# The last pair's token shift: by transfers, or by a product with a shift matrix

**Profile.** How to read it: one execution, slowest core, us unless ns; L and a number is a source line. 1 busy time by engine, 2 the same in 40 slices (tenths; PEclk the granted TensorE clock), 3 DMA queues, 4 the chain that set the end, 5 groups by cost and what they waited for, 6 DMA issues and landing times. The chain is left out here.

```text
span 392.2 us, 9619 instructions; the slowest of 8 cores (387.4 to 392.2 us)
## 1 busy us (share of the span) xinstructions
PE 344.3 (88%) x3128; PEld 264.7 (67%) x3128; DVE 268.3 (68%) x748; ACT 290.8 (74%) x814; POOL 230.6 (59%) x300
## 2 busy tenths in 40 slices
PE   6485999999999999969587988999999999987745
PEld 6354666777777777747355767788787878776635
DVE  3286576666666666662579899898989888875131
ACT  2377788888888888874147879898999999897521
POOL 1069454474564544553768898778697879682110
PEclk9699899999999999999988999999999999999688
DMA  6695400000000060000031111120202111301020
GB/s 169 118 200 121 109 2 3 1 2 2 1 2 1 4 188 7 3 0 3 14 89 34 29 28 29 38 46 14 53 20 51 26 29 36 69 3 29 0 53 15
DMA packets 24809, 16.06 MB, mean 41 GB/s; under 512 B 13676, under 2 KB 21944, under 8 KB 24760
## 3 DMA queue, kind: packets, MB, share of 16 engines
q1 hardware_dynamic: 24008, 14.83, 16.0%
q10 hardware_dynamic: 752, 0.62, 1.0%
HBM read 9.13 MB, written 0.55 MB: 25 GB/s over the span
## 5 line engine op out<-in xcount | busy, mean ns | idle before, releaser
L339 POOL TENSOR_SCALAR f_causal_L<-f_causal_L,rinv 128x128 f32<-128x128 f32 (+3 forms) x128 | 65.3, 534 | 60.5 <-DVE rinv L572 60.5
L425 ACT ACTIVATE f_causal_L<-f_causal_L,nmax 128x256 f32<-128x256 f32 (+3 forms) x128 | 71.2, 559 | 18.9 <-DVE nmax L558 18.9
L558 DVE CUSTOM_DVE_ANT_0 f_causal_L<-bank,f_rows 128x256 f32<-128x256 f32 (+3 forms) x128 | 58.3, 480 | 19.1 <-PE bank L685 19.0
L1222 ACT ACTIVATE f_L<-bank,f_nmax,f_rn 128x128 f32<-128x128 f32 x128 | 56.9, 471 | 0.7 <-DVE f_nmax L1411 0.6
L1082 POOL TENSOR_TENSOR f_causal_L<-f_rows 128x256 f32<-128x256 f32 x64 | 52.0, 834 | 5.8 <-DVE f_rows L1336 5.0
L707 PE MATMUL bank<-ident,f_causal_L 128*128 128x128 f32 x320 | 46.9, 280 | 6.2 <-DVE PT L235 3.4
L1102 POOL TENSOR_TENSOR f_rn<-f_ssq,f_mhalf 128x16 f32<-128x16 f32 x16 | 46.6, 2914 | 8.5 <-issue 7.9
L707 PEld LDWEIGHTS bank<-ident,f_causal_L 128*128 128x128 f32 x320 | 37.4, 143 | 16.9 <-issue 7.6
L729 PE MATMUL bank<-PT,v 128*64 128x512 f32 (+3 forms) x256 | 38.0, 439 | 0.4 <-DVE f_acc L597 0.4
L235 ACT ACTIVATE PT<-bank 128x512 f32<-128x512 f32 x48 | 28.3, 590 | 5.1 <-PE bank L707 5.0
L729 PEld LDWEIGHTS bank<-PT,v 128*64 128x64 f32 x256 | 15.8, 136 | 20.9 <-issue 20.0
(11 more groups left out here) (166 smaller groups left out, 933.7 us busy)
## 6 DMA issues: line engine op xcount, KB each, us to landing
f_causal_L<-f_causal_L SPq DMA_DIRECT2D x28, 128.0 KB, 2.3
f_rows<-bias_rows SPq DMA_DIRECT2D x3, 512.0 KB, 14.2
f_w_raw<-in_L_ffn_wqkv SPq DMA_DIRECT2D x1, 768.0 KB, 5.2
f_rows<-in_L_ffn_wqkv SPq DMA_DIRECT2D x1, 768.0 KB, 7.5
f_w<-in_L_ffn_w SPq DMA_DIRECT2D x2, 341.0 KB
f_acc<-in_L_attn_x SPq DMA_DIRECT2D x2, 256.0 KB, 10.4
f_causal_L<-in_L_attn_Wv SPq DMA_DIRECT2D x2, 256.0 KB, 8.3
f_rows<-bias_rows ACTq DMA_DIRECT2D x2, 256.0 KB, 10.3
```

Of the source, the lines that this page charges most:

```text
L339: nc.gpsimd.tensor_scalar(t, t, rinv[:, h % RING, a, i:i + 1], 1.0, ALU.mult, ALU.mult).then_inc(s_N, 1)
L425: nc.scalar.activation(t, t, ACT.Exp, bias=nmax[:, ep % RING, a, i:i + 1], scale=-1.0, accum_out=rsum[:, ep % RING, a, i:i + 1]).then_inc( ...
L558: nc.vector.tensor_tensor_reduce(out=L[:, p % RING, a, LOFF[i]:LOFF[i] + (i + 1) * P], in0=ps_s[a][i], in1=bias_tab[:, 2 * p + a, T - (i + ...
L1222: nc.scalar.activation(L[:, r, a, k, :], ps_s[a][:, k * P:k * P + P], ACT.Exp, bias=nmax[:, r, a, k:k + 1], scale=rn[:, r, 2 * k + a:2 * k ...
```

**Starting point.**

| | before |
|---|---|
| time, median of 3 runs (lowest, highest) | 393.9 us (393.07, 394.45) |
| the profiled execution | 393.95 us |
| its span on the slowest core, core 0 | 392.2 us |
| spans of the 8 cores | 387.4 to 392.2 us |
| TensorE busy | 344.3 us (88%) |
| VectorE busy | 268.3 us (68%) |
| ScalarE busy | 290.8 us (74%) |
| GpSimd busy | 230.6 us (59%) |

**Computes.**

```python
def shift_token(t):
    t1, t2 = jnp.split(t, 2, axis=-1)
    t2 = jnp.pad(t2, ((0, 0), (1, 0), (0, 0)))[:, :-1]
    return jnp.concatenate([t1, t2], axis=-1)

def _layer(x, wqkv, qs, ksc, wo, lg, lb, w1, b1, w2, b2):
    ...
    x = x + o @ wo
    h = shift_token(x)
    mu = h.mean(-1, keepdims=True)
    var = h.var(-1, keepdims=True)
    h = (h - mu) / jnp.sqrt(var + 1e-05) * lg + lb
    h = h @ w1 + b1
    a, g = jnp.split(h, 2, axis=-1)
    h = a * jax.nn.gelu(g, approximate=False)
    x = x + h @ w2 + b2
    return x
...
xn = _layernorm(x, axis=-1)
x = x + _L0_attn_ref(xn, ...) + _L0_ffn_ref(xn, ...)
```

**Modification.** For the last pair (p = 7) the four transfers and the fifth for its first row are not made. `build_masks` also makes a matrix of 128x256 in which column m has its one at row m - 1 (left half), and column 0 of the right half at row 127. TensorE multiplies with it: the left half moves each token of a tile down by one partition, the right half puts the last token of the tile before into row 0. VectorE copies the unshifted features from `xf` and the shifted ones from PSUM into `hs2`.

```diff
 def build_masks(nc, pool, c, w):
+    nc.gpsimd.memset(w["next_row"][:], 0.0).then_inc(w["s_next_row"], 1)
+    pool.wait_ge(w["s_next_row"], 1)
+    nc.gpsimd.affine_select(out=w["next_row"][:], in_=w["next_row"][:], compare_op=ALU.not_equal, fill=1.0, base=1,
+                            pattern=[[-1, 2 * P]], channel_multiplier=1).then_inc(w["s_next_row"], 1)
...
+LAST = DEPTH * 4 - 1
...
     def mlp_load(p):
+        if p == LAST:
+            return
...
     def mlp_row(p):
-        if p % PER_BATCH < PER_BATCH - 1:
+        if p % PER_BATCH < PER_BATCH - 1 and p + 1 != LAST:
...
     def statistics(p):
         hs, stats, mv, ve = w["hs2"][:, p % 2], w["stats"], w["mv"], w["ve"]
-        dve.wait_ge(mlp[f"hs{p % 2}"], 64 * (p // 2 + 1))
-        if p % PER_BATCH > 0:
-            dve.wait_ge(mlp["row"], 16 * (p // 2 + 1))
+        if p == LAST:
+            dve.wait_ge(att["x_out"], 2 * (p + 1))
+            dve.wait_ge(mlp["hn"], 2 * (p - 1))
+            nc.vector.tensor_copy(hs[:, :, 0:D // 2], pair_tiles(xf, p)[:, :, 0:D // 2]).then_inc(mlp["hs_out"], 1)
+            dve.wait_ge(mlp["shifted"], 1)
+            nc.vector.tensor_copy(hs[:, :, D // 2:D], ps_s[0][:, 0:D].rearrange("p (t d) -> p t d", t=2)).then_inc(
+                mlp["hs_out"], 1)
+            dve.wait_ge(mlp["hs_out"], 2)
+        else:
+            dve.wait_ge(mlp[f"hs{p % 2}"], 64 * (p // 2 + 1))
+            if p % PER_BATCH > 0:
+                dve.wait_ge(mlp["row"], 16 * (p // 2 + 1))
...
+    def shift_last(p):
+        if p == LAST:
+            pe.wait_ge(w["s_next_row"], 2)
+            pe.wait_ge(att["x_out"], 2 * (p + 1))
+            pe.wait_ge(att["exp_even"], FC * 2 * (p + 1))
+            for t in range(2):
+                n = 2 * (p % PAIRS) + t
+                out = ps_s[0][:, t * D // 2:(t + 1) * D // 2]
+                nc.tensor.matmul(out, w["next_row"][:, 0:P], c["xf"][:, n, D // 2:D], start=True, stop=False)
+                last = nc.tensor.matmul(out, w["next_row"][:, P:2 * P], c["xf"][:, n - 1, D // 2:D], start=False, stop=True)
+            last.then_inc(mlp["shifted"], 1)
...
             hidden(pair(s - 4), 2)
             project_v(tile(s - 1, 0))
+            shift_last(pair(s - 3))
             second(pair(s - 4))
```

More of the change, by code:

```diff
@@ L1721, in second @@
     @steps
+    def shift_last(p):
[9 more added lines that the diff above has]
+            last.then_inc(mlp["shifted"], 1)
+    @steps
     def second(p):
@@ L1768 @@
 MLP_SEMS = ["hs0", "hs1", "weights0", "weights1", "w_hi", "w_lo", "stats", "mv", "ve", "rstd", "hn", "T_done", "hT_out", "hT_hi", "hT_lo",
-            "row", "ga_done", "gelu", "H", "y_done", "x_out", "acc"]
+            "row", "shifted", "hs_out", "ga_done", "gelu", "H", "y_done", "x_out", "acc"]
 def transformer_start(nc, ctx, c, w):
@@ L1781, in transformer_start @@
     sb("acc", [P, NT, D])
-    sb("mask", [P, 2, P], F32R), sb("ident_r", [P, P], F32R), sb("bands", [P, 3, P]), sb("mhalf", [P, 2 * FH])
+    sb("mask", [P, 2, P], F32R), sb("ident_r", [P, P], F32R), sb("bands", [P, 3, P]), sb("next_row", [P, 2 * P]), sb("mhalf", [P, 2 * FH])
     rows = sb("rows", [P, H, T])
@@ L1815, in transformer_start @@
     w["attn"] = {n: ctx.enter_context(nc.semaphore("attn_" + n)) for n in ATTN_SEMS}
-    for n in ("prep", "hs_zero", "fill", "stored"):
+    for n in ("prep", "next_row", "hs_zero", "fill", "stored"):
         w["s_" + n] = ctx.enter_context(nc.semaphore("f_" + n))
```

**Effect.** The kernel needs nearly the same time, 0.40% less.

| | before | after |
|---|---|---|
| time, median | 394.09 us | 392.57 us |
| ratio, with its 95% interval | | 0.9960 (0.9940 to 0.9979) |
| the profiled execution | 393.95 us | 394.0 us |
| its span on the slowest core | 392.2 us (core 0) | 392.2 us (core 6) |
| spans of the 8 cores | 387.4 to 392.2 us | 385.2 to 392.2 us |

Each kernel was run 20 times. The two profiled executions have the same span: one execution can't show a difference of 1.5 us. What the change did must be read from the stage it touches, and on more than one core.

What follows compares the result with a forecast made beforehand. The last pair's chain through all engines was taken to set the end. Its statistics start 1.45 us earlier, with products and matrix hidden and nothing added for the clock: 392.5 us, range 391.3 to 393.9.

Steps and rivals of the forecast that it cites:

- The cause of the gain: Last pair's chain at the program's end: VectorE loses its 2.12 us wait for transfers; what the chain gains the core gains.
- The start of the statistics: VectorE, last pair: statistics start near 376.15 us instead of 377.62, 1.45 us less, and everything behind follows.
- the copies: VectorE, ahead of the last statistics: two copies of 128x128, estimated at 0.25 us each, and some 0.1 us of waiting.
- The products fit into TensorE's idle time: TensorE, ahead of the twelve products of 375.56: four half-width products, 0.5 us, fit into 1.08 us of idling.
- The matrix on GpSimd is hidden: GpSimd, during the first attention: fill and selection take about 0.9 us, expected hidden where it mostly waits for others.
- The clock: TensorE's last stretches, granted 0.50 and 0.81: a shorter pause may keep it up or move its rise, up to a microsecond either way.

Runs made afterwards that it cites:

- run 20: Not a label of one run: the kernels before and after the change were each run 20 times, medians 394.09 and 392.57 us.
- the first four experiments: New kernel with transfers put back (395.28 us), unread transfers added (392.58), no shift (393.48), eight delaying copies (400.16); compared with the kernel before.
- the last two: TensorE's last two pauses filled with unread products: in the new kernel 389.7 us, ratio 0.9898; in the kernel before 393.58 us, ratio 0.9982.

**Why the prediction was right.**

**Forecast and outcome.** 392.5 us were forecast, within 391.3 to 393.9 and with 0.57 on faster by over 0.3%; the median came to 392.57 us, ratio 0.9960 (0.9940 to 0.9979). The cause was forecast rightly. That the figure came out within 0.1 us is in part luck, as three errors, told below, nearly cancelled.

**The cause of the gain, as forecast**: VectorE no longer waits for the transfers of the last pair before it takes the pair's statistics. With the four transfers and the fifth put back and waited for, while TensorE still made its shift products, the kernel took 395.28 us (ratio 1.0018, 0.9994 to 1.0041), so all of the gain was gone. With the four made beside the products but not waited for, it took 392.58 us (0.9951). With the statistics delayed by 5.8 us it took 400.16 us, 7.6 more than the new kernel. The wait is on the chain that sets the end; the traffic and the products are not.

**The start of the statistics.** The prediction let the statistics start 1.45 us earlier: it put two copies of 0.25 us and 0.1 us of waits behind VectorE's last gated product of the pair before. (These terms add up to 0.60 us; its times, 375.51 and 376.15, are 0.64 apart.) On the slowest cores the distance from the start of the last attention addition to the statistics went from 4.52 to 2.78 us, 1.74 less. The term that was mis-sized is that of the copies: from the end of the gated product to the statistics it took 0.36 us (375.85 to 376.21), since the second copy started 0.13 us behind the first and did not wait for it. Read off one core, the step was also too small for the others: their distance was up to 6.07 us before, 5.28 on the mean of 8, and 2.77 after, a step of 2.5 us.

**The products fit into TensorE's idle time.** This was forecast and is true, but only just. The four shift products were put at 0.5 us; each is executed as two instructions, and from 374.66 to 375.66 they took 1.0 us. TensorE's idle time ahead of its next products shrank from 1.08 to 0.24 us. The copy that reads the shifted features started 0.24 us after their end: had VectorE been earlier by more than that, it would have waited for them.

**The matrix on GpSimd is hidden.** About 0.9 us was forecast and 0.86 measured (81.12 to 81.98). From the start of the function that builds the masks to GpSimd's next work it is 5.69 to 5.73 us on all 8 cores of both kernels; only GpSimd's idle time shrank, from 1.83 us on core 0 before to 0.98 on core 6 after. Without matrix, products and transfers (the last pair's features left unshifted) the kernel had the ratio 0.9956 (0.9931 to 0.9981), no better than the new one's 0.9960, and a median of 393.48 us.

**The clock.** "Up to a microsecond either way" was forecast, and nothing for it stood in the sum. On the slowest core it went against the change by more than that. Before, the clock had fallen ahead of the last pair's transpositions (0.69 us) and was back for the last twelve products on 6 of 8 cores. Now the transpositions still found the full clock (0.44 us), but after a further pause of 2.07 us the granted clock was 0.50 and stayed there. The last twelve products took 2.93 us on 7 of 8 cores, where before 2 of 8 had them so and the others took 1.60. On the slowest cores of the two profiled executions this makes the sum: 1.74 less to the statistics, 0.25 less for the transpositions, 0.38 more in the first multiplication, 1.33 more in the second, so 16.81 us from the last attention addition to the end became 16.53, and the spans are equal. On the mean of 8 cores it was 18.02 and 15.81: 2.51 less to the statistics, 0.52 less from the transposition to the last GELU, 0.83 more behind it, so that the clock took back only 0.3 us there. With TensorE's pauses filled by products that nobody reads, the new kernel took 389.7 us, ratio 0.9898 (0.9864 to 0.9931), with the last twelve in 1.60 us on all cores: the pauses in the shorter chain are what brought the clock down. They don't decide it alone, since the same pauses of 1.30 and 2.07 us stood on every core, and the clock was at 0.50 from the first multiplication on in five, fell in the course of it in two, and stayed at 1.00 in one. The Trainium skill, TensorE: Matmul & The Clock Gate, Part 1, says: "the default state is throttled, and activity releases the throttle." The trace agrees in that it shows 0.50 after the pauses and 1.00 where they were filled.

**What the metric does to this.** The metric is the slowest core, and the change made the cores less equal. Means over the runs that the ratios count, in us:

| kernel | runs | mean of the 8 spans | slowest span |
|---|---|---|---|
| before, run with the first four experiments | 27 | 390.18 | 392.74 |
| before, run with the last two | 19 | 389.88 | 392.55 |
| after | 19 | 387.35 | 390.69 |
| after, TensorE's pauses filled | 7 | 386.35 | 388.23 |

The runs of the new kernel were not made together with the two groups of the kernel before, but these differ by 0.3 us at most from each other. The mean core gained 2.5 to 2.8 us, near the step of the statistics, and the slowest 1.9 to 2.0: from the mean core to the slowest it is 3.3 us, where it was 2.6 and 2.7. Filling the pauses took 1.0 us off the mean core and 2.5 off the slowest, and left 1.9 between them. So the clock costs most on the core that sets the time, and the 2.4 us that the two profiled executions show on the mean core don't stand for the mean of the runs. Why so little of it shows there is open; the recorded spans don't tell where in the program a core lost its time.

So two terms were too small and one was left out: the step of the statistics (1.45 against 2.5 us on the mean core), the clock (none in the sum, against 1.46 us more on the slowest core of the profiled executions), and the growing distance between mean and slowest core (0.7 us over these runs), of which the clock is likely a part: with the pauses filled that distance is the smallest in the table.

In both profiled executions the slowest core was late long before the last stretch: an attention addition that the others made at 220.3 to 222.6 us came at 224.28 on core 0 before, and one at 219.8 to 221.8 came at 224.26 on core 6 after. On top of that, the clock of that core was near 0.50 from 366 to 372 us. Its last attention addition came at 373.1 and 373.4 us, while the mean of the cores was 369.0 and 369.4. Which core is slowest differs from run to run.

**What to carry to other kernels.**

At the end of this program nothing else filled the wait. There a transfer whose result is needed at once is worth replacing by engines that stand idle, even where it costs them more busy time. Size such a step on all cores, and write down where TensorE's pauses lie afterwards: a shorter chain with the pauses left in it can give part of the gain back through the clock, on the slowest core above all. The old path put back and waited for, and then run beside the new one unread, tell wait from traffic in two runs; a delay put into the same spot shows that the spot sets the end.

**What the runs showed of the hardware that was not expected.**

- The four small transfers landed at different speed from core to core, though each core issued them at the same distance from its addition. The last, of 0.2 KB, took 1.7 us on core 0 of the kernel before and 3.3 us on core 4. From the view of the transfers, core 0 first:

```profile
f_hs<-xf SPq DMA_DIRECT2D x1, 0.2 KB, 1.7
```

```profile
f_hs<-xf SPq DMA_DIRECT2D x1, 0.2 KB, 3.3
```

  What makes the difference was not tried. In the three kernels that waited for the transfers, the mean distance from the last attention addition to the statistics was 5.28 us (before), 4.89 (transfers put back, products kept) and 6.07 (before, TensorE's pauses filled). The Trainium skill, DMA: Bandwidth & Descriptors, Anatomy of one DMA, puts the fixed part of a transfer issued by GpSimd at about 2.0 us, mostly the wait for the receipt of the last byte; these, issued by the sync queue, lie around that figure (1.7 to 3.3).
- Two copies of VectorE from different sources overlapped: 0.21 and 0.28 us long, they started 0.13 us apart.
- The same program got the full clock in its last stretch on one core and the half clock on seven, in one execution. The Trainium skill, TensorE: Matmul & The Clock Gate, Part 1, calls the number of products that a kernel makes at the low clock after its start run-variable. These cores show such a variation at the end of a program, between cores of one execution.
- The kernel with the transfers put back and the products kept was, by the median, 0.8 us slower than the one before, within its interval (ratio 1.0018, 0.9994 to 1.0041). The mean of its 8 spans, over the runs that the ratio counts, is 390.94 us, against 390.18. Nothing in its last stretch shows why (18.00 and 18.02 us). That matrix and products cost this much is unlikely: with the products and unread transfers the mean is 387.85 us, and without matrix, products and transfers 387.80. What it is stays open.
